# A two-layer gated cross-attention kernel: its experts run in two token passes with the neighbouring stages beside them

## The chip, the cores and the metric

The kernel runs on one core of a Trainium2 chip. The metric is the device time of one launch in microseconds (us), lower is better. Four compute engines and a queue of transfers work side by side, each in its own order, and wait for one another through semaphores: TensorE (PE in the profile, its weight loads PEld), VectorE (DVE), ScalarE (ACT), GpSimd (POOL), and SyncE (SP), which issues every DMA here.

## The reference

There are 8 batches of 100 tokens of width 128, and a context of 1444 rows per batch. Four steps follow one another, each on a layer norm of the stream `x`:

```
x = x + tanh(g_xattn[0]) * cross_attention_0(layernorm(x), ctx, mask)      # 16 heads of 8
x = x + tanh(g_ffn[0])   * experts_0(layernorm(x))    # 64 experts of 64, 8 of 4 groups, at most 128 tokens each, and a shared one
x = x + tanh(g_xattn[1]) * cross_attention_1(layernorm(x), ctx, energy)    # each key row scaled by a gate
x = x + tanh(g_ffn[1])   * experts_1(layernorm(x))    # 8 experts of 352, the 2 best of a softmax
```

An expert is `down(silu(gate(x)) * up(x))`, weighted by the router. In layer 0 a token keeps an expert only while fewer than 128 earlier tokens chose it, so the router needs each token's rank over all tokens before it.

## The kernel before, in words

One program per engine is written out by hand; each engine takes its instructions in order, and a helper `step` on DVE makes the next instruction wait for this one. Four stages follow one another.

**Attention** of a layer (`attention` in every engine's part). All of a batch's scores lie in 12 slots, one per tile of 121 keys. In a slot PE makes four score products into two PSUM banks (L1157; in layer 0 a mask product behind each, L1161), ACT takes their exponential (L845), and PE multiplies the slot before with the values (`weigh`, L1178). Beside these, for the next batches: PE makes products for the row maxima (`max_quad`, L1127, 12 quads per batch, two halves each), DVE reduces them (L427 in layer 1, L430 and L434 in layer 0), PE projects keys (`k_chunk`, L1092) and values (`v_chunk`, L1105), ACT and DVE split the keys into a high and a low part, SP copies them into the stacked operand `kst` (L1378), and POOL prepares queries and values. The maxima of batch 0 have no slot to lie beside: they run alone ahead of slot 0, with the key projection of batch 1 between them. The row of maxima goes through a transpose, ACT and a small DMA into the score operand before the first score.

**The end of an attention.** `PARTS` splits the tokens into batches 0 to 5 ("a") and 6 to 7 ("b"). Part a gets its layer norm, transposes, logits and (layer 0) its routing beside the slots of the last batch. ACT takes a square root for it there (`root`, L817). What belongs to part b, the output of the last batch, its layer norm (L332 to L344), split (L572, L573), logits, routing, the ranks of all batches (L1342) and the transpose of the weights (L1321) run alone after the last slot. Then the routing weights go to DRAM (`scratch`) and come back spread over partitions (`wb`).

**Experts.** Layer 0 has 33 units of 128 hidden rows, layer 1 has 22. For each unit: SP loads the weights `wts` (L1433, 192 KB) and two spreads `wb` (L1443 or L1448); ACT copies gate and up weights into a high part (`weights_high`, L921), DVE makes the low part (`weights_low`, L531). All 800 tokens go through each unit as two halves v = 0, 1: PE makes gate and up, three products each (L1266), ACT the silu (L929), DVE silu times up (`prod`, L543), POOL times the routing weight (`weigh`, L769), and PE adds down to a sum (L1284). PE's order in a unit is gate and up of the next unit for both halves, then down of this one for both.

**Between the layers.** After the sum: ACT copies it (L951), PE turns it (L1313), DVE adds it to `xres` (L564); then layer 1's first keys (L1044), its layer norm with a square root on ACT, transposes (L1030), queries (L1036), first values (L1052), query and key stacks, and the first maxima, all in a row. At the end of layer 1: the same sum, turn, add, and one DMA of the output.

SP's order is written out too: weights and spreads of a unit alternate; two loads of the context for layer 1 stand between them (units 16 and 20 of layer 0).

Of the kernel before, what the change touches and what calls it, by code (L numbers as in the profile page):

```python
# [27 lines left out]
F32 = mybir.dt.float32  # L28
F32R = mybir.dt.float32r
BF16 = mybir.dt.bfloat16  # L30
U8 = mybir.dt.uint8
ALU = mybir.AluOpType
# [17 lines left out]
EPS = 1e-5  # L50
TOK = B * S
# [11 lines left out]
ROUTE_ROWS = [128 // F0 * UNITS0, E1]  # L63
SPREADS = 2
RING = 4
# [33 lines left out]
PARTS = {"a": (0, 6), "b": (6, 8)}  # L99

TURN_SLOT, LOGITS_SLOT = 4, 6
# [6 lines left out]
def experts_of(u):  # L108

    lo = 128 * u  # L110
    e = lo // I1
    cut = min(I1 * (e + 1) - lo, 128)
    return [(0, cut, e), (cut, 128, e + 1)] if cut < 128 else [(0, 64, e), (64, 128, e)]


def landed(n, slot, ring, each):
# [10 lines left out]
            "xnT1a_0", "xnT1a_1", "logits0a", "xnT1b", "logits0b", "ranks", "wT0", "moe_sum0", "y0_0", "y0_1", "xnT2_0", "xnT2_1", "q1_0", "q1_1",  # L127
            "xnT3a_0", "xnT3a_1", "logits1a", "xnT3b", "logits1b", "wT1", "moe_sum1", "y1_0", "y1_1"]
ACT_STEPS = ["root0", "xnT0_0", "xnT0_1", "tanh", "energy_exp",
             "root1a", "xnT1a_0", "xnT1a_1", "router0a", "root1b", "xnT1b", "router0b", "wT0", "yT0",  # L130
             "root2", "xnT2_0", "xnT2_1",
             "root3a", "xnT3a_0", "xnT3a_1", "root3b", "xnT3b", "router1", "wT1", "yT1"]
# [5 lines left out]
def flamingo(nc, a, out, scratch):  # L138
    with ExitStack() as ctx:
# [77 lines left out]
        q_f32 = [t2[:, 0:HALF], tmpf[:, 2 * HALF:3 * HALF]]  # L217

# [14 lines left out]

        wts = [sb(f"wts{i}", [128, 3, 128]) for i in range(RING)]
        wb = [sb(f"wb{i}", [128, TOK]) for i in range(RING)]
        sg = [over(tmpf, v * HALF, [128, HALF]) for v in range(2)]
        tu = [over(vaug[0], TOK + v * HALF, [128, HALF]) for v in range(2)]
        hw = [over(tmpf, 2 * HALF, [128, HALF]), over(t2, 0, [128, HALF])]

        x_hi, x_lo = over(qsel, 0, [128, TOK], F32R), over(qsel, TOK, [128, TOK], F32R)  # L240
        w_hi = [over(qst[k // 2], k % 2 * 768, [128, 2, 128], F32R) for k in range(RING)]
        w_lo = [over(qst[k // 2], k % 2 * 768 + 384, [128, 2, 128], F32R) for k in range(RING)]
        yT = over(vaug[0], 0, [128, TOK])
# [4 lines left out]
        rsel = over(vaug[0], 0, [100, B * E0])  # L248
        rsel_b = sb("rsel_b", [100, B, E0], BF16)
        top8 = over(vaug[0], B * E0, [100, B * NG, 8])  # L250
# [3 lines left out]
        wT = over(vaug[1], 0, [64, TOK])  # L254
# [12 lines left out]
        logits_of = {"a": pm[:, 0, :], "b": pm[:, 1, :]}  # L267
        logits_at = pm[:, 0, :]
# [28 lines left out]
        for l in range(2):  # L297
            M[l]["w_in"] = [sem(f"w_in{l}_{i}") for i in range(RING)]
            M[l]["wb_in"] = [sem(f"wb_in{l}_{i}") for i in range(RING)]
# [10 lines left out]
        def _(dve):  # L310
# [18 lines left out]
            def layer_norm(p, part=""):  # L329

                b0, b1 = PARTS.get(part, (0, B))
                several(nc.vector.bn_stats(stats[:, b, :], xres[:, b, :]) for b in range(b0, b1))  # L332
                several(nc.vector.bn_aggr(mv[:, b, :], stats[:, b, :]) for b in range(b0, b1))
                v, r, f = var[:, b0:b1], rstd[:, b0:b1], fix[:, b0:b1]
                step(nc.vector.tensor_scalar(v, mv[:, b0:b1, 1], EPS, None, ALU.add), f"var{p}{part}")

                dve.wait_ge(act_done, ACT_MARK[f"root{p}{part}"])
                step(nc.vector.reciprocal(r, r))
                step(nc.vector.tensor_tensor(f, r, r, ALU.mult))
                step(nc.vector.tensor_tensor(f, f, v, ALU.mult))  # L340
                step(nc.vector.tensor_scalar(f, f, -0.5, 1.5, ALU.mult, ALU.add))
                step(nc.vector.tensor_tensor(r, r, f, ALU.mult))
                for lo in range(b0, b1, HB):
                    several((nc.vector.tensor_scalar(xn[:, b, :], xres[:, b, :], mv[:, b, 0:1], rstd[:, b:b + 1],  # L344
                                                     ALU.subtract, ALU.mult) for b in range(lo, min(lo + HB, b1))),
                            f"xn{p}{part}_{(lo - b0) // HB}")
# [27 lines left out]
            def queries(l):  # L374

                for v in range(2):
                    cols = slice(v * HALF, (v + 1) * HALF)
                    keep = (any_b if l == 0 else ones_f)[:, 0:S].unsqueeze(1).broadcast_to([128, HB, S])
                    dve.wait_ge(pe_done, PE_MARK[f"q{l}_{v}"])
                    step(nc.vector.scalar_tensor_tensor(q_f32[v].rearrange("p (b q) -> p b q", q=S),  # L380
                                                        ps[:, v, 0:HALF].rearrange("p (b q) -> p b q", q=S),
                                                        bq[l][:, 0:1], keep, ALU.add, ALU.mult))
                    step(nc.vector.tensor_copy(qhi[:, cols], q_f32[v]), f"qhi{l}_{v}")
                several((nc.vector.tensor_tensor(qlo[:, v * HALF:(v + 1) * HALF], q_f32[v],
                                                 qhi[:, v * HALF:(v + 1) * HALF], ALU.subtract) for v in range(2)),
                        f"q_ready{l}")

            def energy_gates():
# [12 lines left out]
                     nc.vector.memset(rowmax[:], 0.0), nc.vector.memset(mx_part[:], 0.0)])  # L401
            mask_any()
            dve.wait_ge(x_in, 16)
            layer_norm(0)

            def attention(l):
# [11 lines left out]
                def quad_max(b, k):  # L418
# [4 lines left out]
                    for i in range(2):  # L423
                        bank = pm[0:S, 2 * i:2 * i + 2, 0:MAX_W]
# [53 lines left out]
                def slots(b):  # L478

                    for t in range(KEY_TILES):  # L480
                        if b == 0 and t == ROW_SLOT + 1:
                            scale_gates()
# [12 lines left out]
                        if t >= ROW_SLOT and b < B - 2:  # L495
                            quad_max(b + 2, t - ROW_SLOT)
# [1068 lines left out]
```

## Time and profile before

| what | us |
|---|---|
| two runs, and their median | 1024.35 and 1028.34, 1026.34 |
| the profiled execution, and its span | 1028.06, 1026.3 |
| around the span | 1.76 |
| PE busy | 915.4 (89%) |
| DVE busy | 663.5 (65%) |
| ACT busy | 525.8 (51%) |
| POOL busy | 278.8 (27%) |
| chain that ended last: PE, DVE, ACT | 79%, 9%, 6% |

How to read the rows below. A table by stretch has: the stretch in us from the span's start and its length; for PE, PEld, DVE, ACT and POOL the busy us with the number of instructions; the granted TensorE clock as a share of 2.4 GHz (0.50 is 1.2 GHz); the busy share of the 16 DMA engines; GB/s. A timeline or chain row has the start, the length, the engine, the line and what was written from what; brackets hold the idle time before it and what ended it. A row by form has the number of instructions, the busy us and the mean ns of one, then the engine's idle time before them. Ends of matmuls are modelled, and f32 matmuls have two records each. Buffers share memory, so a tile may have another's name: in the experts `qst<-wts` is a weight split, `tmpf` a silu or a weighted product, `vaug` silu times up.

### The profile page before, as it was taken

What the parts mean: (1) busy time and instruction counts of PE and PEld (TensorE: products, weight loads), DVE (VectorE), ACT (ScalarE), POOL (GpSimd) and SP (SyncE); (2) the same over time, 40 slices, a digit from 0 to 9 for tenths busy, and PEclk for the clock granted to TensorE, in tenths of its full rate; (3) what the DMA queues carried; (4) which work ended last, traced back from release to release, by engine and by line L of the source; (5) the groups of instructions that cost most, each with busy time, mean ns of one, the idle gap of its engine ahead of it and who ended that gap; (6) DMA issues with size and microseconds to landing.
All of it is one profiled execution on the core that took longest, in us unless ns stands there. A gap on an engine that the chain in (4) does not pass through costs nothing.

```text
span 1026.3 us, 24023 instructions
## 1 busy us (share of the span) xinstructions
PE 915.4 (89%) x9702; PEld 616.5 (60%) x9702; DVE 663.5 (65%) x1312; ACT 525.8 (51%) x1104; POOL 278.8 (27%) x274
## 2 busy tenths in 40 slices
PE   4789899999999987599997769999999999886997
PEld 2246566666666664588785335566566566555885
DVE  8867777677776626544555885778778877204553
ACT  4126465665665575233343125676777676643442
POOL 3501111202112000066564500322331232001664
PEclk9569899999999999599999656999999999857999
DMA  7810404225042210156750640504513422103552
GB/s 198 208 38 13 106 31 89 67 52 118 30 89 49 42 33 2 48 167 196 200 178 32 163 88 1 117 31 89 117 52 69 117 42 49 33 1 90 167 174 78
DMA packets 32794, 88.89 MB, mean 87 GB/s; under 512 B 7118, under 2 KB 16011, under 8 KB 32684
## 3 DMA queue, kind: packets, MB, share of 16 engines
q1 hardware_dynamic: 32684, 87.37, 33.5%
q8 instruction: 76, 1.25, 0.5%
q14 instruction: 34, 0.28, 0.1%
HBM read 47.35 MB, written 0.65 MB: 47 GB/s over the span
## 4 chain that ended last, share of the span: by engine, by line
PE 79%; DVE 9%; ACT 6%; DMA 2%; issue 2%; POOL 0%; SPq 0%; POOLq 0%; DVEq 0%; ACTq 0%
PE ps L1157 21%; PE po L1178 16%; PE pm L1127 9%; PE pm L1284 7%; PE ps L1266 5%; PE pm L1266 5%; ACT probs L845 5%; PE ps L1161 4%; PE pc L1092 4%; PE pc L1105 4%; DVE mx_part L427 3%; DVE junk L430 2%; PE pc L1193 1%; DMA wb<-routing 1%; DMA ctxT<-in_ctxT 1%
## 5 line engine op out<-in xcount | busy, mean ns | idle before, releaser
L845 ACT ACTIVATE probs<-ps 121x400 f32<-121x400 f32 (+1 forms) x768 | 356.8, 503 | 213.9 <-PE ps L1161 125.3
L1157 PE MATMUL ps<-qst,kst 128*121 128x400 f32 (+3 forms) x768 | 320.4, 464 | 31.1 <-ACT probs L845 30.2
L427 DVE TENSOR_REDUCE mx_part<-pm 100x2 f32<-100x964 f32 x192 | 213.6, 1158 | 64.1 <-PE pm L1127 64.0
L1157 PEld LDWEIGHTS ps<-qst,kst 128*121 128x121 f32 (+3 forms) x768 | 142.9, 191 | 147.7 <-ACT probs L845 91.9
L1178 PE MATMUL po<-probs,vaug 121*32 121x100 f32 x6144 | 181.7, 262 | 1.3 <-ACT probs L845 1.3
L430 DVE CUSTOM_DVE_ANT_0 junk<-pm,negq 100x964 bf16<-100x964 f32 x128 | 143.7, 1158 | 52.0 <-PE pm L1127 51.7
L1178 PEld LDWEIGHTS po<-probs,vaug 121*32 121x32 f32 x6144 | 137.1, 114 | 55.5 <-ACT probs L845 32.2
L1127 PE MATMUL pm<-khi,qbd 32*100 32x482 f32 x768 | 131.2, 487 | 24.0 <-DVE mx_part L427 12.9
L769 POOL TENSOR_TENSOR tmpf<-vaug,wb 128x400 f32<-128x400 f32 x55 | 61.1, 1111 | 213.9 <-DMA wb<-routing 142.6
L543 DVE TENSOR_TENSOR vaug<-pm,tmpf 128x400 f32<-128x400 f32 x110 | 62.6, 574 | 84.3 <-PE pm L1266 69.4
L1161 PE MATMUL ps<-negT,ident_b 121*121 121x276 bf16 (+1 forms) x384 | 112.0, 292 | 0.0
L929 ACT ACTIVATE tmpf<-ps 128x400 f32<-128x400 f32 x110 | 55.1, 504 | 96.9 <-PE ps L1266 96.9
L1127 PEld LDWEIGHTS pm<-khi,qbd 32*100 32x100 f32 x768 | 47.4, 173 | 91.7 <-issue 31.3
L1266 PE MATMUL ps<-qsel,qst 128*128 128x400 f32 x330 | 98.7, 409 | 1.9 <-DVE vaug L543 1.0
L434 DVE CUSTOM_DVE_ANT_0 junk<-pm,negq 100x482 bf16<-100x482 f32 x128 | 76.7, 655 | 22.7 <-PE pm L1127 22.6
L712 POOL TENSOR_TENSOR vaug<-vraw,early 121x512 f32<-121x512 f32 x24 | 26.8, 1118 | 220.1 <-ACT vraw L869 215.7
L1266 PE MATMUL pm<-qsel,qst 128*128 128x400 f32 x330 | 80.6, 354 | 0.0
L696 POOL TENSOR_TENSOR qst<-qsel,early 96x400 fp32r<-96x400 f32 x64 | 52.7, 853 | 87.4 <-PE po L1178 70.3
L1266 PEld LDWEIGHTS ps<-qsel,qst 128*128 128x128 f32 x330 | 64.9, 201 | 18.5 <-DVE qst L531 2.3
L712 POOL TENSOR_TENSOR vraw<-vraw,late 121x512 f32<-121x512 f32 x24 | 26.5, 1103 | 174.7 <-ACT vraw L869 174.5
L1266 PEld LDWEIGHTS pm<-qsel,qst 128*128 128x128 f32 x330 | 63.6, 197 | 0.1
L769 POOL TENSOR_TENSOR t<-vaug,wb 128x400 f32<-128x400 f32 x55 | 61.6, 1120 | 0.6 <-PE pm L1284 0.6
(199 smaller groups left out, 830.3 us busy)
## 6 DMA issues: line engine op xcount, KB each, us to landing
kst<-khi SPq DMA_DIRECT2D x128, 180.5 KB, 3.8
wb<-routing SPq DMA_DIRECT2D x102, 200.0 KB, 3.7
ctxT<-in_ctxT SPq DMA_DIRECT2D x16, 722.0 KB, 4.4
kst<-klo SPq DMA_DIRECT2D x64, 180.5 KB, 3.9
wts<-in_experts SPq DMA_DIRECT2D x55, 192.0 KB, 2.6
qsel<-qhi SPq DMA_DIRECT2D x16, 100.0 KB, 2.2
kst<-kst SPq DMA_DIRECT2D x7, 180.5 KB, 3.8
wb<-routing SPq DMA_DIRECT2D x4, 300.0 KB, 3.5
```

Of the source, the lines that this page charges most:

```text
L427: ins = nc.vector.tensor_reduce(parts[:, 2 * i:2 * i + 2, j, x], bank, AX, ALU.max)
L430: ins = nc.vector.tensor_tensor_reduce(junk[:, i], bank, mask, 1.0, -3e38, ALU.add, ALU.max, parts[:, x + i, j, 0:1])
L434: ins = nc.vector.tensor_tensor_reduce(junk[:, i, g % 2, :], pm[0:S, g, 0:MAX_W], negq[:, NK - MAX_W:NK], 1.0, -3e38, ALU.add, ALU.max, pa ...
L543: nc.vector.tensor_tensor(tu[v], pm[:, 2 + v, 0:HALF], sg[v], ALU.mult)\
L769: nc.gpsimd.tensor_tensor(hw[v], tu[v], wb[slot][:, v * HALF:(v + 1) * HALF], ALU.mult).then_inc(m["weighted"], 1)
L845: nc.scalar.activation(probs[t % 2][0:r, g * GQ:(g + 1) * GQ], ps[0:r, n % 2, 0:GQ], ACT.Exp, scale=SCALE).then_inc(s["probs_ready"], 1)
L1127: mm = nc.tensor.matmul(pm[0:S, bank, 0:MAX_W], qbd[b % 2][rows, j * S:(j + 1) * S], khi[b % 2][rows, lo:lo + MAX_W], start=True, stop=Tru ...
L1157: mm = nc.tensor.matmul(ps[0:r, n % 2, 0:GQ], kst[b % 2][0:rows, g, t * KEY_TILE:t * KEY_TILE + r], qst[b % 2][0:rows, g * GQ:(g + 1) * GQ ...
L1161: mm = nc.tensor.matmul(ps[0:r, n % 2, 0:GQ].rearrange("p (j q) -> p j q", q=S)[:, :, MASK_ROWS:S], ident_b[0:r, 0:r], negT[0:r, t, MASK_R ...
L1178: mm = nc.tensor.matmul(po[32 * j:32 * j + 32, g * S:(g + 1) * S], vaug[b % 2][0:r, t, 9 * h:9 * h + 32], probs[t % 2][0:r, h * S:(h + 1) ...
L1266: mm = nc.tensor.matmul(dst, w, x, start=(k == 0), stop=(k == 2))
L1284: nc.tensor.matmul(pm[:, v, 0:HALF], wts[slot][:, 2, :], hw[v], start=False, stop=False, skip_group_check=True).then_inc(m["down_done"], 1)
```

## The change

- **Two passes.** `PARTS` becomes batches 0 to 3 ("a") and 4 to 7 ("b"). The experts run over all units with the 400 tokens of a, and then over all units again with those of b: 66 and 44 half units, numbered n. Each half unit loads its weights anew, splits them anew on ACT and DVE, and has one spread of 400 columns. Gate and up have two PSUM banks each, the rings get deeper (7 weights, 5 spreads, 3 splits, 3 products), and down runs two half units behind gate and up.
- **Beside the first pass:** the output of attention's last batch (n = 0 to 2), the layer norm of part b (n = 3, 4), its transposes (7), split (8), logits (9), exponential on ACT (10 or 11), routing on DVE (from 11), ranks of part b on PE (18), weights turned (20 or 16), and their way through DRAM. What part a needs (layer norm, logits, routing, ranks, weights) lies beside the last batch's slots.
- **Beside layer 0's second pass:** keys of batches 0 and 1 of layer 1 (from n = 30, through one bank, `pc`), their values (from 33), their stacks (n = 36 to 39 and 53 to 56), the first pass's sum, turn, layer norm and queries of part a (n = 36 to 46), and their query stacks. The sum and the queries of part b lie beside the slots of layer 1's batch 0. In layer 1 the first half of the output leaves during the second pass.
- **Inverse square roots** of the three later layer norms are made on DVE alone, from an integer seed and three Newton steps; ACT has no square root there.
- **First maxima of layer 1:** `EARLY_PAIRS` is 0, so none of them lies beside the second pass; the code for it is there and makes no instruction. All 12 quads run after the second pass (PE waits for its last `prod`), without key projections between them.
- The rows of ones for the shared expert go to DRAM once, during attention 0; POOL no longer refills `vaug`.

```diff
-PARTS = {"a": (0, 6), "b": (6, 8)}
+PARTS = {"a": (0, HB), "b": (HB, B)}
+W_RING, SPLIT_RING, WB_RING, H_RING = 7, 3, 5, 3
+LAG = 2
+STATS_AT, NORM_AT, TURN_AT, SPLIT_AT, LOGITS_AT, ROUTER_AT = 3, 4, 7, 8, 9, 10
+ROUTE_AT, RANKS_AT = [11, 11], 18
+ACROSS_AT = [20, 16]
+SCRATCH_AT = [22, 17]
+EARLY_K = [UNITS0 - 3, UNITS0 - 2, UNITS0 - 1, UNITS0 + 1, UNITS0 + 2, UNITS0 + 4]
+EARLY_V = [UNITS0, UNITS0 + 3, UNITS0 + 6, UNITS0 + 9, UNITS0 + 13, UNITS0 + 17]
+FIRST_MAX, MAX_STEP, EARLY_PAIRS = UNITS0 + 16, 2, 0
 # DVE
-            def layer_norm(p, part=""):
...
-                dve.wait_ge(act_done, ACT_MARK[f"root{p}{part}"])
+            def inverse_roots(part):
...
+                step(nc.vector.tensor_scalar(f.bitcast(I32), v.bitcast(I32), 1, None, ALU.arith_shift_right))
+                step(nc.vector.tensor_scalar(r.bitcast(I32), f.bitcast(I32), -1.0, float(ROOT_SEED), ALU.mult, ALU.add))
+                for _ in range(3):
+                    step(nc.vector.tensor_tensor(f, r, r, ALU.mult))
+                    step(nc.vector.scalar_tensor_tensor(f, f, -0.5, v, ALU.mult, ALU.mult))
+                    step(nc.vector.scalar_tensor_tensor(r, f, 1.5, r, ALU.add, ALU.mult))
+            def experts(l):
+                units = UNITS[l]
+                for n in range(2 * units):
+                    prod(l, n)
+                    if n + 2 < 2 * units:
+                        weights_low(l, n + 2)
+                    rest_of_half(l, n)
+                    if l == 0:
+                        first_half(n)
+                    elif n == units + FIRST_OUT + 1:
+                        moe_out(1, "a")
 # ACT
+            def experts(l):
+                units = UNITS[l]
+                for n in range(2 * units):
+                    silu(l, n)
+                    if n + 2 < 2 * units:
+                        weights_high(l, n + 2)
...
+                    if n == ROUTER_AT + l:
+                        router(l, "b")
...
+                            if n == EARLY_K[i] + 1:
+                                early_k_high(i // 3, i % 3)
 # PE
+                def gate_up(n):
+                    v, slot = n // units, n % SPLIT_RING
+                    pe.wait_ge(m["w_low"], n + 1)
...
+                    if n >= 2:
+                        pe.wait_ge(m["silu_done"], n - 1)
+                    product(gate_bank[n % 2][:, 0:HALF], w_hi[slot][:, 0, :], w_lo[slot][:, 0, :], x_hi[v], x_lo[v])\
...
+                    if n >= 2:
+                        pe.wait_ge(m["prod_done"], n - 1)
+                    product(up_bank[n % 2][:, 0:HALF], w_hi[slot][:, 1, :], w_lo[slot][:, 1, :], x_hi[v], x_lo[v])\
...
+                for n in range(2 * units):
+                    gate_up(n)
+                    if n >= LAG:
+                        down(n - LAG)
+                    beside_half(l, n)
...
+                        if n == EARLY_K[i]:
+                            if i >= 1:
+                                pe.wait_ge(A[1]["klo_ready"], i)
...
+                            early_k(i // 3, i % 3)
 # SP
+                for n in range(2 * units):
+                    if n + W_RING < 2 * units:
+                        weights(n + W_RING)
+                    if n == SCRATCH_AT[l]:
+                        rows_out("b")
+                    if n + WB_RING < 2 * units:
+                        spread(n + WB_RING)
+                    if l == 0:
+                        if n == SCRATCH_AT[0]:
+                            context(1, 0, 0)
+                            context(1, 1, 1)
+                        for b in range(2):
+                            for g in range(G):
+                                if n == EARLY_KST[b] + g:
+                                    sp.wait_ge(A[1]["klo_ready"], b * 3 + 3)
+                                    stack_part(b, g)
```

## Rows read from the trace of the kernel before

**Rows 1.** Busy time by stretch: the experts, what lies around them, the end.

```profile
404.40:436.30 31.90, 16.82 (x84) 13.99 (x84) 15.78 (x66) 9.18 (x16) 1.11 (x2) 0.58 0.15 40
436.30:552.40 116.10, 114.45 (x504) 93.29 (x505) 55.41 (x94) 42.02 (x91) 70.69 (x65) 0.98 0.58 170
552.40:606.00 53.60, 33.51 (x116) 14.87 (x114) 45.44 (x72) 10.55 (x16) 19.41 (x19) 0.63 0.53 120
606.00:631.60 25.60, 24.30 (x206) 13.59 (x204) 13.37 (x13) 10.97 (x23) 0.00 (x0) 0.50 0.01 1
918.20:942.30 24.10, 13.10 (x48) 10.45 (x48) 11.10 (x35) 9.15 (x16) 1.12 (x2) 0.64 0.15 40
942.30:1018.10 75.80, 75.17 (x328) 60.77 (x329) 38.37 (x61) 27.48 (x58) 47.65 (x43) 0.98 0.51 154
1018.10:1026.30 8.20, 1.59 (x11) 0.93 (x9) 1.50 (x2) 0.82 (x1) 0.00 (x0) 0.86 0.19 50
```

**Rows 2.** Chain that ended last: the down products of two units, 15 units apart.

```profile
492.50 1.34 PE pm L1284 x4
...
545.20 1.34 PE pm L1284 x4
```

**Rows 3.** Timeline of PE: the two down products of one unit.

```profile
509.91 0.83 PE L1284 MATMUL pm<-tmpf,wts 128*128 128x400 f32 x2
...
510.58 0.83 PE L1284 MATMUL pm<-t,wts 128*128 128x400 f32 x2
```

**Rows 4.** Groups by form: the experts' work on DVE, POOL and ACT.

```profile
L543 DVE TENSOR_TENSOR vaug<-pm,tmpf 128x400 f32<-128x400 f32 x110 | 62.6, 574 | 84.3 <-PE pm L1266 69.4 <-POOL tmpf L769 14.0 <-POOL t L769 0.8
...
L769 POOL TENSOR_TENSOR t<-vaug,wb 128x400 f32<-128x400 f32 x55 | 61.6, 1120 | 0.6 <-PE pm L1284 0.6
...
L929 ACT ACTIVATE tmpf<-ps 128x400 f32<-128x400 f32 x110 | 55.1, 504 | 96.9 <-PE ps L1266 96.9
...
L531 DVE TENSOR_TENSOR qst<-wts,qst 128x256 fp32r<-128x256 f32 x55 | 36.5, 666 | 24.6 <-ACT qst L921 23.3
...
L921 ACT CAST qst<-wts 128x256 fp32r<-128x256 f32 x55 | 22.0, 404 | 32.3 <-DMA wts<-in_experts 32.0
```

**Rows 5.** One line of the kernel, L531: shortest, median and longest ns.

```profile
L531 DVE TENSOR_TENSOR qst<-wts,qst x55: 415/426/1310, 413.0 to 1008.6; 128x256 fp32r<-128x256 f32 x55
```

**Rows 6.** Timeline of attention 0's last batch: PE behind ACT's table loads.

```profile
371.32 0.44 PE L1157 MATMUL ps<-qst,kst 128*121 128x400 f32 x1 [1.94 <-ACT probs L845]
```

**Rows 7.** Timeline of ACT, attention 1's last batch: the load for the square root.

```profile
877.79 1.28 ACT L817 ACT_TABLE_LOAD   x1
```

**Rows 8.** Timeline of PE behind it.

```profile
881.16 1.08 PE L1157 MATMUL ps<-qst,kst 97*121 97x400 f32 x2 [2.07 <-ACT probs L845]
```

**Rows 9.** Timeline of PE at the full clock: one key chunk.

```profile
632.69 0.97 PE L1092 MATMUL pc<-ctxT,late 128*128 128x482 f32 x2
```

**Rows 10.** Chain that ended last: the ranks of all batches.

```profile
420.53 3.34 PE pc L1342 x36
```

**Rows 11.** Timeline of DVE: a small step; a reciprocal and group maxima of six batches.

```profile
369.98 0.17 DVE L340 TENSOR_TENSOR fix<-fix,var 100x6 f32<-100x6 f32 x1
...
390.08 2.55 DVE L586 RECIPROCAL ctxT<-ctxT 100x384 f32<-100x384 f32 x1
...
393.26 3.36 DVE L588 MAX8 vaug<-ctxT 100x8 f32<-100x8 f32 x48
```

**Rows 12.** One tile, `khi`: shortest, median, longest ns; SPq is SP's issue.

```profile
L1378 SPq DMA_DIRECT2D kst<-khi x128: 507/598/1888, 17.9 to 848.9; - x128
...
L855 ACT ACTIVATE khi<-pc,late x21: 660/662/663, 576.2 to 823.5; 128x482 fp32r<-128x482 f32 x14, 128x480 fp32r<-128x480 f32 x7
L414 DVE SCALAR_TENSOR_TENSOR klo<-pc,late,khi x21: 708/710/719, 579.0 to 824.5; 128x482 fp32r<-128x482 f32 x14, 128x480 fp32r<-128x480 f32 x7
```

**Rows 13.** Chain that ended last: ten of the first maxima of layer 1.

```profile
590.94 10.70 DVE mx_part L427 x10
```

**Rows 14.** Timeline of PE: the first score of layer 1.

```profile
606.05 1.02 PE L1157 MATMUL ps<-qst,kst 97*121 97x400 f32 x2
```

More of the change, by code:

```diff
@@ L50 @@
 EPS = 1e-5
+ROOT_SEED = 0x5f3759df
 TOK = B * S
@@ L112, in experts_of, with spread_landed @@
     cut = min(I1 * (e + 1) - lo, 128)
[L113 removed]
+    return [(0, cut, e), (cut, 128, e + 1)] if cut < 128 else [(0, 128, e)]
+def spread_landed(l, n):
+    return 16 * sum(len(experts_of(k % UNITS1)) if l else 1 for k in range(n % WB_RING, n + 1, WB_RING))
 def landed(n, slot, ring, each):
@@ new lines, in weights_high, with silu @@
+                if n >= SPLIT_RING:
+                    act.wait_ge(m["up_ready"], n - (SPLIT_RING - 1))
+                nc.scalar.copy(w_hi[n % SPLIT_RING][:], wts[n % W_RING][:, 0:2, :]).then_inc(m["w_high"], 1)
+            def silu(l, n):
+                m = M[l]
+                act.wait_ge(m["gate_ready"], n + 1)
+                if n >= 2:
+                    act.wait_ge(m["prod_done"], n - 1)
+                nc.scalar.activation(sg[n % 2], gate_bank[n % 2][:, 0:HALF], ACT.Silu).then_inc(m["silu_done"], 1)
@@ L1243, in slots @@
                         beside(b, t)
-                for k in range(QUADS):
+                for k in range(0 if l == 0 else EARLY_PAIRS // 2, QUADS):
                     max_quad(0, k)
-                    if k in FIRST_K_AFTER:
+                    if l == 0 and k in FIRST_K_AFTER:
                         k_chunk(1, FIRST_K_AFTER.index(k))
@@ L1325, in _ @@
+                for n in range(2 * units):
[3 more added lines that the diff above has]
+                    beside_half(l, n)
+                for n in range(2 * units - LAG, 2 * units):
+                    down(n)
             pe.wait_ge(consts_early, 16)
@@ L1334, in _ @@
             attention(0)
-            turn(1, "b")
-            logits(0, "b")
-            experts(0, opening=True)
-            pe.wait_ge(dve_done, marks["chosenb"])
-            for b in range(B):
-                for c in range(b + 1):
-                    mm = nc.tensor.matmul(pc[0:S, b * E0:(b + 1) * E0], (before_b[:] if c == b else ones_b[0:S, 0:S]),
-                                          rsel_b[:, c, :], start=(c == 0), stop=(c == b))
-            step(mm, "ranks")
-            weights_across(0, E0)
             experts(0)
-            first_k(1)
-            transpose_tokens(2)
-            queries(1)
-            first_v(1)
             attention(1)
-            turn(3, "b")
-            logits(1, "b")
-            experts(1, opening=True)
-            weights_across(1, E1)
             experts(1)
+            sum_out(1, "b")
         @block.sync
@@ new lines, in weights, with spread @@
+                def weights(n):
+                    if n >= W_RING:
+                        sp.wait_ge(m["down_done"], n - (W_RING - 1))
+                    sp.dma_start(wts[n % W_RING][:], a[f"experts{l}"][bass.ds(n % units, 1)].rearrange("a p c n -> p (a c) n"))\
+                        .then_inc(m["w_in"][n % W_RING], 16)
+                def spread(n):
+                    v, u = n // units, n % units
+                    if n >= WB_RING:
+                        sp.wait_ge(m["weighted"], n - (WB_RING - 1))
+                    base, to = v * ROUTE_ROWS[l], wb[n % WB_RING]
```

1014 lines of the change are left out of this document (607 added, 407 removed), and 3 rows, old and new, of the table PE_STEPS.

## The prediction

> **What bounds the kernel now.** Read the shares of the chain that ended last first: PE holds 79% of it, so any time that PE stands still is nearly pure loss. Then the table by stretch [rows 1] says where it stands still. From the last value product of attention 0 (404.4) to the first score of attention 1 (606.05) there are three pieces: 31.9 us with PE busy for 16.8, the experts' 116.1 with PE busy for 114.5, and 53.6 with PE busy for 33.5. The same two open pieces lie around layer 1's experts: 24.1 us with 13.1 busy ahead of them, and 8.2 us with 1.6 busy behind. In the open pieces the granted clock is 0.58 to 0.64, so even what PE does there goes at 1.2 GHz for most of the time.
>
> Inside the experts PE is the bound. Two units' down products, 15 units apart, are 52.70 us apart [rows 2]: 3.513 us a unit. The two down products of a unit start 0.67 apart [rows 3], which leaves (3.513 - 1.34) / 4 = 0.54 for each group of three gate or up products. Nothing else comes near: per unit DVE has 2 x 0.57 + 0.67, POOL 2 x 1.12, ACT 2 x 0.50 + 0.40 [rows 4]. So the experts can't shrink; what the change can win is the open pieces, and what it can lose is the experts' evenness.
>
> **The change part by part.** The sum is made against the profiled execution, 1028.06 (span 1026.3 and 1.76 around it), which is 1.7 above the median of the two runs; the differences are then taken off the median, 1026.3.
>
> *A half unit.* PE: 0.54 + 0.54 + 0.67 = 1.757 us (half of 3.513); 66 take 116.0, 44 take 77.3, no gain and no loss. ACT's weight copy and DVE's low part double in number: ACT 0.50 + 0.40, DVE 0.57 + 0.43 (the median of L531 [rows 5]), POOL 1.12, all under 1.757, so PE hides them. The weights' traffic doubles: 192 KB and 200 KB every 1.757 us is 229 GB/s, against 170 at a DMA share of 0.58 [rows 1]; in proportion 0.78, hidden as long as the rings hold.
>
> *The last batch of each attention.* The square root goes from ACT, and with it two table loads in each: PE stood 1.94 us behind them in layer 0 and 2.07 in layer 1 [rows 6 to 8]. That is -4.0. What comes: the ranks of part a at slot 7 wait for a routing on DVE that starts only after slot 3 (some 10 us of small steps in some 9 us of slots: +1.7), and ACT gets two weight copies and a turn between its exponentials (+0.5 a layer). Together -1.3; bounds -5 and +4.
>
> *Beside the first and second pass of layer 0, on PE.* Six key chunks: 0.97 with the drain, 0.80 by columns (482/400 of 0.67) [rows 3, 9], 4.8. Six value chunks of four products, by columns 0.85 each, 5.2. Ranks of part b: 26 of 36 products, 3.34 for all at the low clock [rows 10], so 1.2. The output of the last batch, two turns, logits, weights, the sum's turn, queries and four zero products: some 30 small ones, 4.5. Together 15.7.
>
> *Where PE has to stand still in these passes.* (1) Start: ACT copies the output and loads the silu's table (1.28) before its first silu, and PE's second turn waits for DVE behind that: 1.5. (2) Lumps on DVE. A half unit leaves DVE 0.76; the low weights of n+3 are wanted 2.2 us after DVE could have them. So a lump costs PE what exceeds 2.2, and one that follows closely what exceeds 0.76. In the first pass: n = 3 (12 steps of 0.17 and their gaps, and the statistics: 2.9 [rows 11]) 0.7; n = 4 (1.2) 0.4; n = 11 (reciprocal of 256 columns 1.7, two more: 2.5 [rows 11]) 0.3; n = 12 and 13 (16 maxima of 0.07) 0.7; n = 14 (2.4) 1.6; n = 16 (2.7) 1.2; in all 5. Where a lump's first step meets a product on POOL it waits up to 1.1 longer, which over ten lumps gives 12; PE's own work beside could hide it all, 0. L531's median stands near its shortest, its longest 0.9 above [rows 5], so I take 8, and 3 for the second pass, which has the layer norm of part a alone. (3) Key chunks share one bank: behind gate come silu 0.50, weight copy 0.40, key copy 0.66, then DVE's low part 0.71 [rows 4, 12], 2.3 in a row, while PE has 0.54 + 0.67 to do; 1.1 for each of five chunks that follow closely, 6 with the value chunks'; bounds 0 and 9. (4) ACT changes its table to the exponential at n = 10 and back: 2 x 1.28 [rows 7] in an engine with 0.86 to spare: 1.5. (5) Stacks: SP issues three copies of 0.6 a half unit, four in a row, twice [rows 12], beside its own 0.9: a microsecond late per half unit, with five spreads ahead: 2; bounds 0 and 10. (6) The last down waits for DVE and POOL: 1. Together 23; bounds 4 and 45.
>
> On (4) the trace shows loads of 1.28 and the next activation at once. The Trainium skill, "ScalarE: Activation LUTs", section "What ACT_TABLE_LOAD costs", counts a drain of 1.38 with every switch, 2.66 in all. By that, the four switches of the two passes would cost 5.5 more on ACT; the rows above show no such drain, and the sum stays with them.
>
> *From the first half unit to the first score.* 116.0 + 15.7 + 23 = 154.7. Then the first maxima, alone as before: 0.5 for the first product, 24 halves of 1.07 (ten in 10.70 [rows 13]), 25.7, and from the last of them to the first score 606.05 - 601.64 = 4.4 [rows 14] (row of maxima, two engines, one DMA). 30.6, all of it open, since no maxima lie beside the second pass. Together 185.3 where 201.65 stood: -16.3.
>
> *Attention 1, first batch.* It loses three value chunks and gains the sum's turn, turns and queries on PE and some 8 us on DVE, whose reductions fill 2.2 of a slot of 3.2 at the full clock; the first 25.6 us run at 1.2 GHz with PE busy for 24.3 [rows 1], and will after the same idle stage: 0; bounds -4 and +5.
>
> *Layer 1's experts.* 918.2 to 1018.1 are 99.9 now. Then: 77.3, beside on PE 3.7, start 1.5, a clock still low at entry [rows 1] 2.5, lumps (layer norm, softmax) 3.5, table 1, last down 1: 90.5. -9.4; bounds -15 and 0.
>
> *The end.* ACT's copy, the turns, the add and the output are halved on the path [rows 1]: of 8.2 some 1.9 go.
>
> Sum: -1.3 - 16.3 + 0 - 9.4 - 1.9 = -28.9; 1026.3 - 28.9 = 997.4, say 997.
>
> **The rivals.**
>
> *PE never waits.* If lumps and handshakes fit beside PE's extra work, stalls are 4 in each layer: layer 0 -35.3, layer 1 -14.9, in all -53, 973. For it: DVE is at 55.4 of 116.1 us now. Against it: the key handshake of 2.3 is longer than what PE has beside it.
>
> *DVE becomes the bound, slower than before.* POOL multiplies for 1.12 of 1.757 us, and DVE's low weights stand behind it. If each took the longest time of L531, 1.31 [rows 5], a DVE half unit is 1.88, over PE's 1.757: 124.3 for layer 0, and now every piece of DVE's beside work adds: 30, and twenty waits of 1.1, 22; with 8.5 of start, handshakes and end 184.8, plus 30.6: +13.8. Layer 1: 82.9 + 10 + 12, +5. In all +16, 1042. It decides from a mean of 1.18 for the low weights (1.757 - 0.57). For it: the low part is now made right behind the product that starts POOL, in every half unit. Against it: the median of 0.43. The Trainium skill, "GPSIMD Engine Reference", section "1. Specifications", says that POOL's SBUF interfaces are shared with VectorE, with contention where a DVE instruction has two SBUF inputs, as the low part has; by that rule this rival gets its chance, and the spread of L531 agrees.
>
> *The clock.* A PE that stands still for a microsecond or two may fall to 1.2 GHz, where a half unit takes 3.5. After the idle stage ahead of 606 it stayed there for 25.6 us with PE busy for 24.3 [rows 1]; within the experts, busy for 114.5 of 116.1, it kept 0.98. Six falls (as many as I count lumps over 1 us and key chunks in a row) of 7 us each, an estimate well under those 25.6, cost half of 42, +21: 1018. For it: stalls of 1 to 2 us are in my own sum. Against it: at 1.2 GHz PE is so much the bound that it has no gaps left.
>
> **How the numbers follow.** My forecast has 0.53, with its own range 984 to 1014; PE never waits 0.20; DVE the bound 0.12; the clock 0.15. 2% of 1026 (about what a measurement can tell from no change) lies at 1006 and 1047. Faster by more: most of the forecast (0.39), the first rival (0.20), a little of the clock: 0.61. Slower by more: the far half of DVE's case and mishaps, 0.06. Between: 0.33. The range holds 8 in 10: from 968, below the first rival, to 1026, which leaves out most of DVE's case and the tail of the clock's.
>
> **What would show it right or wrong.** Right: half units 1.76 apart where nothing lies beside; 66 of them and what is beside in 150 to 160 us; no square root on ACT; 24 reductions at 1.07 alone ahead of the first score, some 31 us behind the last down; PE's waits in the first pass put down to DVE's low weights and `prod`. Wrong: a mean of over 1.1 for the low weights (DVE's case), a granted clock under 0.9 in the passes (the clock's), PE idle behind `wb` or `wts` for more than 10 us (the transfers, which I cost at 2), or a slower attention 1.

## The result, and the profile after

The kernel after takes 1180.2 us (median of 11 runs) against 1026.9 of the kernel before beside it: ratio 1.150, 95% interval 1.146 to 1.153. I had forecast 997. The profiled execution's span is 1181.7.

The first reading is the table by stretch, cut at three marks that both kernels have: the last value product of attention 0, the first score of attention 1, its last value product, the end. In the kernel before these stretches take 201.7, 312.2 and 108.1 us. After (columns as in [rows 1]: the stretch, its length, busy time of PE, PEld, DVE, ACT and POOL with counts, granted clock, DMA share, GB/s):

```profile
401.27:770.73 369.46, 228.23 (x708) 146.53 (x708) 127.44 (x284) 67.78 (x154) 90.16 (x89) 0.73 0.30 89
770.73:1085.51 314.78, 297.69 (x4049) 187.70 (x4047) 221.38 (x292) 205.96 (x440) 62.27 (x65) 0.91 0.26 62
1085.51:1181.70 96.19, 85.39 (x387) 68.36 (x387) 52.21 (x127) 40.79 (x95) 48.70 (x44) 0.97 0.66 174
```

Three of the four stretches are near the forecast. Its -1.3 for the last batches is +0.3 for attention 0 and -1.6 for attention 1: attention 0 ends 3.1 us earlier instead of 0.3 later, attention 1 takes 314.8 instead of 310.6, and the rest takes 96.2 (108.1 - 9.4 - 1.9 = 96.8). All of the loss stands in the first row: layer 0's experts with the first maxima take 369.5 where I had 185.3. The first maxima behind the second pass are as forecast too (740.57 to the first score at 770.73 is 30.2, forecast 30.6; 24 halves in 25.75, at the pace of [rows 13]). DVE's timeline of the kernel after:

```profile
740.57 25.75 DVE L498 TENSOR_REDUCE mx_part<-pm 100x2 f32<-100x964 f32 x24 [10.81 <-PE pm L1371]
```

So the 184 us are lost ahead of the maxima, in the 66 half units themselves. The table of waits of that stretch names who waits (engine, tile, line, released by: us in all, times, longest):

```profile
ACT w_hi L1128 <- DMA wts<-in_experts: 226.6, 56, 12.1
...
POOL tmpf L961 <- DMA wb<-routing: 117.8, 21, 46.8
POOL oraw L961 <- DMA wb<-routing: 84.1, 22, 5.5
```

Everything waits for transfers; yet the DMA share of the stretch is only 0.30, about half of before's 0.58 in its experts [rows 1]. That contradiction is the clue. SP's own timeline shows the pace: it stands 4 us in every issue of weights, and the period is 4.5 to 4.9 us instead of 1.757.

```profile
440.62 4.30 SPq L1760 DMA_DIRECT2D wts<-in_experts  x1
444.96 0.49 SPq L1771 DMA_DIRECT2D wb<-routing  x1
445.50 3.95 SPq L1760 DMA_DIRECT2D wts<-in_experts  x1
449.49 0.49 SPq L1771 DMA_DIRECT2D wb<-routing  x1
```

The DMA view of 430 to 460, in 40 slices (busy share of the 16 engines in tenths, GB/s, then the issues with the median time to landing), shows what the share hides: a plateau of 49 GB/s at one tenth, with a burst of some 240 once in a period.

```profile
DMA  1171111173111172111136111137211118211116
GB/s 47 55 266 49 48 49 49 49 201 127 51 48 51 49 240 92 49 50 51 49 116 223 61 48 51 47 83 237 61 54 51 47 57 227 86 46 51 47 51 184
...
wts<-in_experts SPq DMA_DIRECT2D x8, 192.0 KB, 12.3
wb<-routing SPq DMA_DIRECT2D x7, 200.0 KB
```

In the plateau few engines work and the rest are idle. What works there is the spread: in layer 0 the change made it one DMA of 200 KB, `[2, 64, 400]`, two rows of `scratch` to 64 partitions each, where the kernel before has two DMAs of one row to 64 partitions each. Layer 1, which still issues one DMA per row, lost nothing.

**Theory:** a DMA is split by its outermost count; this one, with two, runs on two engines. Its 100 KB to each, behind 12 KB of weights (192/16), at 24.5 KB a us (49/2) are 4.6 us. Weights behind it on those two engines land late, and SP stands in their issue. **Rivals:** the doubled traffic itself; packets half as long; many reads of the same few rows; SP's time for issuing; and DVE, which I had named. DVE's case falls with a row of the tile of low weights (durations in ns, shortest, median, longest): they have their old median [rows 5], and their mean, 0.48 us (52.9 us in 110), is far from the 1.18 from which that case decides.

```profile
L648 DVE TENSOR_TENSOR w_lo<-wts,w_hi x110: 415/425/1480, 390.5 to 1170.6; 128x256 fp32r<-128x256 f32 x110
```

### The profile page after: what moved, and what is told of

Same layout as the page of the kernel before. It is cut to its first block, busy times and chain, and to the rows that moved or that the text cites. A ratio compares the mean times of both kernels' runs of the same rounds, so it can differ in the third digit from the quotient of the medians.

```text
span 1181.7 us, 24417 instructions
## 1 busy us (share of the span) xinstructions
PE 975.1 (83%) x9702; PEld 635.3 (54%) x9702; DVE 686.1 (58%) x1428; ACT 530.0 (45%) x1152; POOL 271.5 (23%) x272
## 2 busy tenths in 40 slices
DMA packets 47709, 99.73 MB, mean 84 GB/s; under 512 B 7494, under 2 KB 38419, under 8 KB 47596
## 4 chain that ended last, share of the span: by engine, by line
PE 30%; DMA 6%; DVE 5%; issue 4%; ACT 3%; SPq 3%; POOL 1%; POOLq 0%; DVEq 0%; ACTq 0%
PE ps L1405 10%; PE po L1426 7%; DMA wb<-routing 4%; PE pm L1371 3%; DVE mx_part L498 3%; ACT probs L1049 2%; DMA wts<-in_experts 2%; PE ps L1611 2%; PE pm L1611 2%; PE po L1640 2%; PE pc L1344 1%; PE pc L1331 1%; SPq L1760 1%; SPq L1787 1%; PE pm L1640 1%
## 5 line engine op out<-in xcount | busy, mean ns | idle before, releaser
L648 DVE TENSOR_TENSOR w_lo<-wts,w_hi 128x256 fp32r<-128x256 f32 x110 | 52.9, 481 | 198.7 <-ACT w_hi L1128 198.4
L1371 PE MATMUL pm<-khi,qbd 32*100 32x482 f32 x768 | 134.0, 497 | 21.6 <-DVE mx_part L498 10.2
L1128 ACT CAST w_hi<-wts 128x256 fp32r<-128x256 f32 x110 | 44.2, 402 | 230.5 <-DMA wts<-in_experts 230.5
L1611 PE MATMUL ps<-qsel,w_hi 128*128 128x400 f32 x220 | 120.9, 550 | 10.8 <-DVE w_lo L648 10.8
L1611 PE MATMUL pm<-qsel,w_hi 128*128 128x400 f32 x220 | 87.4, 397 | 0.0
L1611 PEld LDWEIGHTS ps<-qsel,w_hi 128*128 128x128 f32 x220 | 50.1, 228 | 39.2 <-DVE w_lo L648 25.3
L659 DVE TENSOR_TENSOR qhi<-pm,tmpf 128x400 f32<-128x400 f32 x55 | 31.5, 573 | 54.7 <-ACT tmpf L1136 38.0
L1409 PEld LDWEIGHTS ps<-negT,ident_b 121*121 121x121 bf16 (+1 forms) x384 | 53.0, 138 | 3.3 <-issue 3.3
```

The costliest lines, as they stand in the source:

```text
L1371: mm = nc.tensor.matmul(pm[0:S, bank, 0:MAX_W], qbd[b % 2][rows, j * S:(j + 1) * S], khi[b % 2][rows, lo:lo + MAX_W], start=True, stop=Tru ...
L1409: mm = nc.tensor.matmul(ps[0:r, n % 2, 0:GQ].rearrange("p (j q) -> p j q", q=S)[:, :, MASK_ROWS:S], ident_b[0:r, 0:r], negT[0:r, t, MASK_R ...
L1611: mm = nc.tensor.matmul(dst, w, x, start=(k == 0), stop=(k == 2))
```

## The experiments

Experiments 1 to 4 ask whether it is the two engines; 5 to 10, what is left above the forecast.

**1. Two spreads again, everything else as after.**

```diff
...
-                        sp.dma_start(to[:], scratch[0][base + 2 * u:base + 2 * u + 2, :].unsqueeze(1)
-                                     .broadcast_to([2, 64, HALF])).then_inc(m["wb_in"][n % WB_RING], 16)
+                        for i in range(2):
+                            sp.dma_start(to[64 * i:64 * i + 64, :],
+                                         scratch[0][base + 2 * u + i:base + 2 * u + i + 1, :].broadcast_to([64, HALF]))\
+                                .then_inc(m["wb_in"][n % WB_RING], 16)
```

> The kernel after, with each of layer 0's spreads issued as two DMAs of 64 partitions with one source row each, as the kernel before has it. Two-engines theory (one DMA whose source counts two rows outermost is carried by two of the 16 DMA engines, and its 4.6 us set the pace of layer 0's half units): half units fall from 4.6 to near 1.76 us, the wait of ACT's weight copies for the weights (227 us in all) all but goes, layer 0's experts take 150 to 170 us instead of 336, and the kernel 995 to 1020. Doubled-traffic rival (192 KB and 200 KB a half unit are too much for the DMA engines): the bytes are the same, so 1150 to 1185. Issue rival (SP's time for issuing is the bound): one issue more per half unit, so no faster than 1180.

Measured: 1024.2 us, 156 less than after; ratio to before 0.998 [0.994, 1.001]. Layer 0's stretch falls from 369.5 to 213.9. The table by stretch of this kernel, its first and last row:

```profile
401.16:615.01 213.85, 168.13 (x708) 118.86 (x708) 130.92 (x284) 67.53 (x154) 94.23 (x89) 0.89 0.54 155
...
920.77:1016.30 95.53, 84.77 (x387) 67.79 (x387) 51.91 (x127) 40.88 (x95) 48.51 (x44) 0.98 0.68 174
```

Its DMA view of 430 to 460, the same slices as above, has no plateau:

```profile
GB/s 313 162 65 248 168 100 22 0 0 31 289 132 98 199 230 135 288 190 37 55 250 179 236 212 122 17 0 20 246 196 171 283 135 36 64 231 203 203 231 154
...
wb<-routing SPq DMA_DIRECT2D x22, 100.0 KB, 2.8
wts<-in_experts SPq DMA_DIRECT2D x11, 192.0 KB, 2.6
```

Weights land in 2.6 us instead of 12.3, with the same bytes, long packets and rows and one issue more. Doubled traffic, short packets and issuing are out as the cause of the 156. ACT's wait for weights is 39.0 in all (I expected it to go but for little), and the time is 4 above the top of what I expected: something is left, below.

**2. The other way round: the kernel before, with one DMA for both rows of a unit** (`[2, 64, 800]`, 400 KB).

> The kernel before, with only layer 0's spread changed to one DMA over two source rows. Two-engines theory: 409.6 KB a unit on two engines at the 22 GB/s each that the trace of after suggests is 9.2 us a unit instead of 3.51; 33 units: +185, about 1210. Doubled-traffic and issue rivals: the same bytes and one issue fewer per unit, so 1020 to 1030.

Measured: 1204.0 us (a single run), 178 more, where I expected 185. The low weights of one unit and the next are 8.7 us apart (664.3 to 707.6 for five units), and the plateau is there (its DMA view of 500 to 640):

```profile
GB/s 51 49 96 53 98 64 84 49 58 98 51 48 94 52 99 48 226 86 65 52 99 48 60 90 51 100 50 69 252 59 53 95 50 97 58 95 51 49 99 51
```

So the form of the spread costs as much without two passes, with long packets and undoubled weights.

**3. Experiment 1, with eight of the first maxima beside the second pass** (`EARLY_PAIRS` 8 for 0).

> The first experiment's kernel, with 8 of the next layer's 24 first maxima (one every second half unit from the 49th) beside the second pass instead of behind it. If the 25.7 us of maxima are open time: 8 x 1.07 = 8.6 less behind the second pass, some 3 to 4 more of PE within it, so 4 to 6 us faster than the first experiment. If the second pass is bound by DVE or by handshakes there, what is won behind is lost within: within 2 us of it.

Measured: 1016.8, ratio to before 0.992 [0.989, 0.995], 7.4 less than experiment 1 (expected 4 to 6); the layer 0 stretch is 202.1 for 213.9. The maxima behind the pass are open time, as the forecast had it. In one profiled execution each, more went (11.8) than 8 x 1.07; the low weights of the 33rd half unit are already 3 us earlier there, so not all of it is the maxima's.

**4. One DMA, 128 partitions, from one row.**

```diff
-                        sp.dma_start(to[:], scratch[0][base + 2 * u:base + 2 * u + 2, :].unsqueeze(1)
-                                     .broadcast_to([2, 64, HALF])).then_inc(m["wb_in"][n % WB_RING], 16)
+                        sp.dma_start(to[:], scratch[0][base + 2 * u:base + 2 * u + 1, :].broadcast_to([128, HALF]))\
+                            .then_inc(m["wb_in"][n % WB_RING], 16)
```

> The kernel after, with each of layer 0's spreads still one DMA of 128 partitions and 200 KB, but from one source row instead of two (leaves out the second expert of a unit: its weight row is replaced by the first one's). Two-engines theory: the outermost count is 128, so the DMA is spread over all 16 engines and the kernel comes out with the first experiment, 995 to 1020. Doubled-traffic rival: the same bytes, 1150 to 1185. A rival by which many reads of few rows in memory are slow: still fewer rows, so not faster than 1180. If it is the number of DMAs that counts, it stays at 1180 too.

Measured: 1013.6 (a single run), the stretch 210.7. As many DMAs and bytes as after, fewer rows, and the loss is gone: neither the number of DMAs nor reads of few rows caused it. What is left is the outermost count of two, and that the source has a third dimension; experiment 5 keeps the third dimension and changes the count.

**5. Eight copies of each routing row, one DMA of sixteen rows to eight partitions each.**

```diff
...
+                        sp.dma_start(to[:], scratch[0][8 * (base + 2 * u):8 * (base + 2 * u) + 16, :].unsqueeze(1)
+                                     .broadcast_to([16, 8, HALF])).then_inc(m["wb_in"][n % WB_RING], 16)
...
+                    sp.dma_start(scratch[l][at:at + c * e, :].rearrange("(r c) n -> r c n", c=c),
+                                 wT[part][0:e, :].unsqueeze(1).broadcast_to([e, c, HALF])).then_inc(m["w_out"], 16)
...
```

> The kernel after, with every routing row of layer 0 written eight times behind one another, so that a spread is one DMA again, but over 16 source rows to 8 partitions each. What is left of the first experiment above my forecast is 25 us in layer 0. Issue theory (SP issues without a pause in the second pass: 0.58 for the weights and 1.1 for two spreads are all of a half unit's 1.757, so every further copy is time lost): one issue fewer gives SP about 0.5 a half unit back, 1008 to 1016. Bytes rival (the DMA engines at a share of 0.84 are the bound there): the same bytes and 1.4 MB of writing more, 1022 to 1030.

Measured: 1026.8, ratio 0.998 [0.995, 1.002]; the stretch 214.1, like experiment 1's 213.9. Sixteen rows are as good as two DMAs, and an issue less per half unit wins nothing (with 1.4 MB more to write): my issue theory of the rest is not borne out. Where the stacks lie, all 16 engines are busy (this kernel's windows of 10 us, columns as above):

```profile
520.00:530.00 10.00, 8.13 (x41) 6.22 (x40) 9.08 (x19) 3.11 (x9) 6.66 (x6) 1.00 1.02 244
530.00:540.00 10.00, 9.45 (x46) 7.56 (x45) 6.21 (x12) 4.34 (x12) 6.50 (x7) 1.00 1.06 254
...
560.00:570.00 10.00, 6.58 (x26) 4.19 (x24) 4.00 (x7) 2.23 (x6) 4.24 (x5) 1.00 1.06 215
570.00:580.00 10.00, 6.28 (x17) 3.87 (x17) 2.42 (x6) 1.91 (x5) 2.40 (x3) 0.66 1.04 225
```

So once all engines carry the spreads, bytes do count, but in lumps: 4.3 MB of stacks on top of 392 KB a half unit.

**6. Experiment 1, with the key stacks issued at the end of the second pass.**

```diff
-EARLY_QBD, EARLY_QST, EARLY_QSEL, EARLY_KST = [UNITS0 + 14, UNITS0 + 18], UNITS0 + 20, UNITS0 + 14, [UNITS0 + 3, UNITS0 + 20]
+EARLY_QBD, EARLY_QST, EARLY_QSEL, EARLY_KST = [UNITS0 + 14, UNITS0 + 18], UNITS0 + 20, UNITS0 + 14, [2 * UNITS0 - 5, 2 * UNITS0 - 4]
```

> The first experiment's kernel, with the 24 copies for the first two batches' key stacks issued at the 61st to 65th half unit, when SP has no more weights and spreads to issue, instead of from the 36th and the 53rd. Issue theory and bytes theory alike: 24 x 0.6 = 15 us of SP and 4.3 MB less in the second pass, 8 to 14 us faster than the first experiment, 1010 to 1016; the copies then lie beside the 25.7 us of first maxima, whose stretch has no DMA now. Rival (the rest is the key chunks' handshakes and DVE's lumps, as my forecast had it): within 3 us of the first experiment, 1021 to 1027.

Measured: 1019.5, ratio 0.993 [0.989, 0.996], which lies between the two expectations. By stretch, in one profiled execution each, layer 0 takes 201.4, 12.5 less than in experiment 1, as both transfer theories had it; attention 1 takes 312.1 for 305.8 and gives half of it back. What stays in layer 0 is engines waiting for each other: in the half units with a key or value chunk PE stands still for a microsecond each. This kernel's timeline of PE (in brackets the idle time before, and what ended it):

```profile
486.26 1.07 PE L1543 MATMUL pc<-ctxT,late 128*128 128x480 f32 x2 [1.01 <-DVE klo L672]
...
490.12 1.14 PE L1550 MATMUL pc<-late,ctxT 128*121 128x128 f32 x8 [1.01 <-DVE klo L672]
```

Between the two, its timeline of ACT has the copy of the key chunk, which stands behind a silu and a weight copy:

```profile
488.61 0.66 ACT L1141 ACTIVATE khi<-pc,late 128x480 fp32r<-128x480 f32 x1
```

and its timeline of DVE the low part, behind `prod` and the low weights, which sets the bank free:

```profile
489.35 0.71 DVE L672 SCALAR_TENSOR_TENSOR klo<-pc,late,khi 128x480 fp32r<-128x480 f32 x1
```

From one chunk to the next is 3.86 us, not 1.757.

**7. All together:** experiment 5's copies, 6's stacks, 3's eight maxima, the second context four half units behind the first, and SP's wait for the second half's routing rows moved to the first spread that reads them.

> All of it together: eight copies of each routing row and one spread over 16 rows, the stacks issued from the 61st half unit, the second context read four half units behind the first, SP's wait for the second half's routing rows moved from where they are written to the first spread that reads them, and 8 of the first maxima beside the second pass. If transfers are what is left: the second pass within 1.9 us a half unit, layer 0's experts 158 to 165 us, 990 to 1000. If handshakes and lumps are: 1003 to 1012, the sum of the parts' gains without the transfers' share.

Measured: 998.4, ratio 0.970 [0.964, 0.975]; from the last value product to the first maximum behind the pass 167.9, against my 158 to 165 for transfers alone; the time is within the 990 to 1000 that I gave them. Transfers were most of the rest, not all.

**8. Two copies of each row, one DMA of four rows to 32 partitions each.**

> The kernel after, with every routing row of layer 0 written twice, so that a spread is one DMA over four source rows to 32 partitions each (in the fifth experiment: sixteen rows to 8 partitions). If the outermost count is the number of DMA engines that carry it: 51.2 KB of spread and 12.3 KB of weights to each of four engines; at the rate that two engines had in the kernel after (102.4 + 12.3 KB in 4.6 us, 25 KB a us) that is 2.5 us a half unit where neither lumps nor handshakes set the pace, so layer 0 lies between the 370 us of after and the 214 of the fifth experiment: 235 to 260, the kernel 1045 to 1070. If any count over two is as good as another: 1020 to 1035.

Measured: 1051.8 (a single run), the stretch 248.3: both inside the ranges of the first theory. Between the 22nd and the 29th low weights a half unit takes 2.65 us (expected 2.5), and the plateau is now at twice the height (this kernel's DMA view of 430 to 460):

```profile
GB/s 108 263 102 96 141 227 97 83 208 158 102 95 130 251 117 100 121 263 93 97 251 130 96 193 183 95 100 185 193 96 89 219 167 97 132 251 97 101 270 114
```

Two rows 49 GB/s, four rows 97, sixteen no plateau: each engine moves some 24.5 KB a us, and with two or four rows outermost as many work. The profile gives only the mean over the 16 engines, but that mean bears the number out: in a plateau of the kernel after the share is 0.13, which is 2.1 of 16 (its window, columns as above):

```profile
433.00:436.00 3.00, 1.89 (x6) 1.06 (x6) 0.98 (x2) 0.81 (x2) 1.03 (x1) 0.77 0.13 49
```

The counts of packets under 512 B on the profiles' pages agree. From after (7494) they rise by 924 = 66 x 14 in experiment 4 and by 1980 = 66 x 30 in experiment 1; from before (7118) they fall by 990 = 33 x 30 in experiment 2. That is what comes out if every engine that carries a DMA adds one small packet to it: two for a spread of two rows, 16 for one of a single row.

**9. Experiment 7 with experiment 1's spreads in place of the copies.**

> The seventh kernel with the first experiment's spreads in place of the eight copies (two DMAs of 64 partitions from one row each). In the seventh the 0.8 MB of copies are written together with the two context reads, and layer 0's 29th low weights still came 6.8 us behind the one before. If bytes at that place are what stands there: within 3 us of the seventh or faster, 992 to 1000. If the second issue a half unit is what hurts once stacks are out of the way: 1002 to 1010.

Measured: 1002.0, ratio 0.977 [0.970, 0.985], at the lower edge of the second range, with an interval that overlaps experiment 7's. Layer 0 is 2.3 shorter than there (187.2 for 189.5), attention 1 six longer. It doesn't decide between copies and two DMAs.

**10. Experiment 9, with the chunks at every second half unit.**

```diff
-EARLY_K = [UNITS0 - 3, UNITS0 - 2, UNITS0 - 1, UNITS0 + 1, UNITS0 + 2, UNITS0 + 4]
-EARLY_V = [UNITS0, UNITS0 + 3, UNITS0 + 6, UNITS0 + 9, UNITS0 + 13, UNITS0 + 17]
+EARLY_K = [UNITS0 - 3, UNITS0 - 1, UNITS0 + 1, UNITS0 + 9, UNITS0 + 11, UNITS0 + 13]
+EARLY_V = [UNITS0 + 3, UNITS0 + 5, UNITS0 + 7, UNITS0 + 15, UNITS0 + 17, UNITS0 + 19]
```

> The ninth kernel, with the twelve key and value chunks of the next layer at every second half unit from the 30th to the 52nd (before: six keys and three values within ten half units). In the sixth experiment a half unit with a chunk took 3.9 us instead of 1.76, with PE waiting 1.0 for DVE's low part of the key chunk before it each time. If it is that handshake (a chunk's bank comes free only when ACT and DVE are through): a chunk in every second half unit leaves PE its 0.8, and 6 to 12 us go, 983 to 993. If it is the chunk's work as such on PE and POOL: no gain, 995 to 1000.

Measured: 991.5, ratio 0.966 [0.961, 0.971]: the fastest version, 3.4% under the kernel before. It is 10.5 less than experiment 9, within the range for the handshake. Layer 0's stretch is 6.5 shorter, with the chunks' work on every engine unchanged, so the handshake was the price; the other 4 lie in the other stages, where the edit changes nothing. Its table by stretch, the first row:

```profile
400.69:581.38 180.69, 156.50 (x710) 113.74 (x709) 131.23 (x284) 67.30 (x154) 94.57 (x89) 0.94 0.65 183
```

## Why the prediction was wrong, point by point

**The step that failed** is in the half unit: "192 KB and 200 KB every 1.757 us is 229 GB/s ... in proportion 0.78, hidden as long as the rings hold". I added the bytes of a half unit and held them against the mean of 16 engines. The form of the DMA that carries half of them changed, and I gave that edit no cost at all; it isn't among the lines of the diff that I kept. By it two engines carried 100 KB each in 4.6 us, 2.6 times the half unit. Undone alone it gives back 156 us; alone in the kernel before it costs 178. My list of what would prove me wrong did hold the line that came true, PE idle behind `wts` and `wb`, but with 2 us as its price.

The Trainium skill has the rule, in "DMA: Bandwidth & Descriptors", section "Why a DMA increments its semaphore by 16 and not by 1": a DMA runs on the largest number of engines, up to 16, that divides the outermost counts of both its sides. By that rule the spread gets two (source 2, destination 128); the plateaus at 49 and 97 GB/s and the lack of one at sixteen rows agree with it.

**The second step that failed,** smaller, is (5), stacks: "a microsecond late per half unit ... 2; bounds 0 and 10". With the spreads put right, layer 0 still takes 213.9 - 185.3 = 28.6 more than forecast. The traces of experiments 1 and 6 divide it so: the key stacks 12.5 (experiment 6); the contexts and SP's wait for the routing rows at the 22nd half unit, which had no term, and behind which the low weights of the 30th came 7.5 us after those before them, 5.7; POOL, which waits for the query stacks in its own order while the next products stand behind (low weights 55 to 57 of experiment 6 take 8.5 us for 3.5), 5. The wait, in experiment 6's table of waits:

```profile
POOL qst L892 <- DMA qsel<-qlo: 4.2, 1, 4.2
```

That is 23, where I had 2 and no more than 10. Only the 12.5 comes from an edit; the 5.7 and the 5 are read from traces, and neither was taken out alone.

**(3), key chunks:** the mechanism was right (ACT's copy, then DVE's low part, then the next chunk) and the size of one too: 1.757 + 0.80 + 1.1 = 3.66, measured 3.86. But I counted five such places, and value chunks queue behind the same bank. Low weights 30 to 44 take 46.4 us in experiment 6 where 24.6 for 14 half units, at most 10 for PE's chunks and 6 for stalls make 40.6: 6 short. Experiment 10 gets 6.5 back by taking the chunks apart. With the 23 that makes 29 of the 28.6; with two of its terms not tried alone, that the sum closes proves little.

**What held.** In the first pass, where no transfer is late, low weights 2 to 21 take 47.0 us in experiment 6, 13.6 over 19 half units; start, lumps, ranks and table together had 12.2 in the forecast, small turns of PE not counted. From 22 to 29, with nothing beside, seven take 12.3: 1.757 each. Layer 1's experts and the end, 96.2 for 96.8. Without transfer lumps and with spaced chunks (experiment 10) the stretch comes to 180.7 with a third of the maxima moved inside, near the forecast's 185.3 less the 8.6 of those eight, plus their products on PE.

**What was luck.** Attention 1 came out within 4.2 of its forecast because a loss and a gain that the forecast lacks nearly cancel. The second row of maxima behind its first score stands at 79.7 us from that score before and at 92.8 after, so 13.1 are lost by then, where the forecast had 0; a new stretch at 1.2 GHz lies there (last section). At the end only 2.6 are left of them: 10.5 come back, where the forecast had 1.6. It took off only the wait behind the square root's table loads, but in the kernel before the granted clock is also low for most of the last batch behind them (0.54, 0.95, 0.56 and 0.50 in the stretches from 880 to 918), and after it is 1.00 there. PE's timelines of that row, before and after, then the windows of the two last batches, before and after:

```profile
685.72 0.25 PE L1140 MATMUL pc<-early,rowmax 100*128 100x100 f32 x1
...
863.54 0.25 PE L1388 MATMUL pc<-early,rowmax 100*128 100x100 f32 x1
```

```profile
910.00:918.20 8.20, 7.29 (x102) 4.77 (x94) 0.00 (x0) 3.02 (x7) 0.00 (x0) 0.50 0.01 2
...
1045.00:1085.51 40.51, 36.08 (x607) 23.68 (x599) 14.38 (x51) 29.29 (x69) 4.27 (x4) 1.00 0.13 39
```

**The rivals.** DVE is not the bound (low weights at 425 ns median). The clock did fall, to 0.73 over the first row, under the 0.9 that I had named as that rival's sign; but experiment 1 changes only the spreads, and with them the 156 us go and the clock comes back to 0.89 (0.94 from 404 to 585), so it followed the waits. "PE never waits" was never near.

## What to carry to other kernels

When a DMA changes its shape, cost it by how many engines it can run on, not by its bytes over all sixteen: keep a count that 16 divides outermost on both sides (here source counts of 16, 64 and 128 showed no plateau, 2 and 4 did), or issue it in pieces. In a profile, a low DMA share together with long waits for DMA is the mark of it; look at the GB/s in fine slices for a plateau. Then look at lumps: a ring of seven hides the mean of the traffic, not four stacks in a row.

## What the runs showed that was not expected

**A sequencer stops in the issue itself.** SP's issue of weights took 0.33 us at best and 4 us while the two engines were behind (L1760, up to 6.73; in experiment 1 its median is 0.34 and its longest 0.96), so a slow DMA holds back every other transfer that SP has to issue after it.

**The clock falls near the start of attention 1.** In the ten kernels with two passes, queries and sum of the second half lie in batch 0's slots. In each of them PE stands 1.5 us for one row of maxima some 40 us behind the first score, and within 3 us the granted clock goes to its lower level, 1.2 GHz, for 17 to 34 us (31 in experiment 10). In the two kernels with one pass, before and experiment 2, PE doesn't stand at that row and the clock stays at 2.4 GHz there (in before granted clock 1.00 from 638 to 710). Experiment 10's timeline of PE:

```profile
625.24 0.31 PE L1388 MATMUL pc<-early,rowmax 100*128 100x100 f32 x1 [1.51 <-DVE rowmax L515]
```

and its windows of 8 us from there, with the granted clock in the third column from the right:

```profile
621.00:629.00 8.00, 6.08 (x83) 3.86 (x79) 6.83 (x10) 3.81 (x9) 0.00 (x0) 0.90 0.07 17
629.00:637.00 8.00, 7.48 (x60) 3.93 (x63) 5.26 (x5) 4.16 (x9) 3.46 (x5) 0.50 0.47 109
...
653.00:661.00 8.00, 8.00 (x83) 4.75 (x83) 5.06 (x5) 4.39 (x9) 0.00 (x0) 0.68 0.00 0
661.00:669.00 8.00, 8.00 (x112) 5.26 (x101) 6.41 (x8) 6.08 (x14) 1.79 (x2) 1.00 0.01 3
```

That the stall caused the fall was not tried; it stays open, as does what would be won by taking the row of maxima out of its way. The stage took 305.8 us in experiment 1, with some 28 of them at 1.2 GHz, and 319.1 in experiment 5, with some 70, in one execution each; whole runs of one kernel differ as much (1017 to 1031 in experiment 1), so how much of that is the kernel's is not shown.
